# Filler products on TensorE in two waits, an expert's weights in two transfers, and an earlier expert stage in odd sections of a Mamba and expert block

## The chip, the cores and the metric
The kernel runs on one core of one Trainium2 chip. The metric is the device time of one execution in microseconds; the median of the runs counts. All arithmetic is fp32.

## The reference, cut to what matters
x is 4 batches of 1024 tokens of 256 values. c is 4 x 256 and gives six modulation vectors for each batch.

```python
mod = (silu(c) @ wmod).reshape(4, 6, 1, 256)         # sa, ca, ga, sb, cb, gb
h = layernorm(x) * (1 + ca) + sa
# "attention": a selective scan (Mamba)
xr = layernorm(h, w, b) @ in_proj_w                  # 256 -> 2 x 512: xs, res
xs = silu(causal_depthwise_conv(xs, 4 taps))
xp = xs @ x_proj_w                                   # dr (128), B (16), C (16)
delta = softplus(dr @ dt_proj_w + dt_proj_b)
state[d, n] = exp(delta * A) * state + delta * B[n] * xs    # along 1024 tokens
y = (sum_n state * C[n] + xs * D) * silu(res)
x = x + ga * (y @ out_proj_w + h)
# expert stage
h = layernorm(x) * (1 + cb) + sb
e = argmax(softmax(gelu(h[last token] @ Wp1 + bp1) @ Wp2 + bp2))     # one expert for a batch
x = x + gb * (h + 0.3 * ((gelu(h @ W1[e] + b1[e]) @ W2[e] + b2[e]) @ Wo + bo))
```

## The kernel before, in words
**Sections and slots.** The 4 x 1024 tokens are eight sections S of 512 tokens, two for each batch. A section has 16 slots, one for each n of the state, and a slot has four positions, one for each block dt of 128 channels: 64 positions in a section. In a slot, ScalarE makes the four exponentials exp(delta * A) into two PSUM banks pA (L678), GpSimd makes delta * B * xs in two instructions of 128x1024 into h (L564, `product`), VectorE runs four scans (L944), TensorE turns three of the four token tiles (`turn`, L1162, into pH), and VectorE adds them, scaled by C, to y (L954, `add_tile`); the fourth tile goes by GpSimd (z, L573) and TensorE (pY, L1170). An exponential waits until the scan two before it has left its bank.

**Steps laid over the slots.** Each engine walks the same positions in program order; tables say at which position of which section a step is issued, and semaphores order the engines among each other. Nothing is moved at run time: an instruction that waits holds all behind it on its engine. `PRE_POS` holds the steps of the next section: ln1 to hn (two layernorms), hnT, in0 to in3, conv0 to conv3 (at 20 to 32, each conv with four products of 512 columns on TensorE, L1248), silu_x at 33 (Silu of 128x2048 on ScalarE), dr, bc, dt, ct, softplus, delta, du. silu_g at 64 + 33 is the Silu of res of the section itself, at position 33 of it; for the last section it is at 28. `POST_POS` holds the steps of a piece (256 tokens) behind the scan, in half sections H = 2S + pos // 32: the A steps (oproj, x1, xh, xhT) of piece a = H - 4 and the B steps (up0, up0b, up0_out, up1, up1b, up1_out, gelu, down, eout, fin) of piece b = H - 5. So the A steps of a piece end (xhT_out at 26 in a first half) just ahead of the half in which its B steps are (7 to 21 in a second half: positions 39 to 53 of the section). In the last section some A steps of batch 3 are added (`EXTRA_POS`); xhT_out of piece (3, 0) is at 33 and the output projection oproj of (3, 1), which waits for it, at 34.

**The expert stage.** up0, up0b, up1 and up1b are four steps of two products of 256 columns each (L1319: h2T with w_1, 16 instructions in all) into one PSUM bank; ScalarE copies each half out with its bias b1 (up0_out, up1_out, L827), then does gelu over 128x1024 (L832). Each of Silu, Gelu and the pair Exp and Ln needs its table in ScalarE; loads stand where the function changes, and `exp_and_ln()` (L671) puts one by hand. `load_expert` (L480 on) reads the chosen expert's number and issues on SyncE w_1 (512 KB), b1, w_2 (512 KB), b2; up0 waits for w_1 and b1 together (s_e1 at 32 for each batch). For batches 0 to 2 it is issued in the loop, for batch 3 in the tail.

**Head and tail.** Before the first slot TensorE does the modulation products (into pY for the first batch, then pA and pq), and then the steps of section 0 (`HEAD_POS`); section 0's chain to the first scan goes hn, hnT, in, conv, dr, dt, bc, and B's rows go through DRAM (brow_d) and come back spread over all partitions (b_bc). VectorE makes modulation vectors beside that; SyncE sends them to DRAM (L406) and fetches pre_row (L408) ahead of B's rows (L423). After the last slot `TAIL` is an order written out by hand: the rest of the A steps, the choice of the expert of batch 3 (sel steps), and then the four pieces of batch 3 through up, gelu, down, eout, fin. There a matmul of fp32 is two instructions of TensorE, as everywhere in this kernel.

## Time and profile before
| | us |
|---|---|
| median of 3 runs (lowest, highest) | 1167.92 (1166.26, 1174.42) |
| profiled execution: its own time | 1172.57 |
| profiled execution: span of the instructions | 1170.8 |
| mean granted clock of TensorE | 0.895 of full speed |
| busy: TensorE, VectorE, ScalarE, GpSimd | 930.1, 1014.8, 718.7, 924.7 |

Times in the views are microseconds from the span's start. The granted clock is TensorE's share of its full 2.4 GHz. "Idle before" names what released the engine, found from semaphores; a row of a window gives the stretch, its length, the busy us (and instructions) of TensorE's matmuls, its weight loads, VectorE, ScalarE and GpSimd, the granted clock, the share of the transfer engines and GB/s; "issue" is a wait whose releaser the profile doesn't show. L12 is line 12 of the kernel before.

### The profile page before, as it was taken

To read this page: it belongs to the slowest core of one execution; us is meant where nothing else is said; L and a number is where in the kernel's file an instruction comes from. 1 tells how busy PE (TensorE), PEld (TensorE's weight loads), DVE (VectorE), ACT (ScalarE), POOL (GpSimd) and SP (SyncE) were. 2 spreads that over 40 slices of the span, in tenths; PEclk is the share of its full clock that TensorE was granted. 3 is DMA by queue.
4 is the path that set the end of the run, shared out by engine and by line. 5 is a ranking of instruction groups with operands and counts; after the bars stand their busy time and mean duration, and the time that the engine had idled before them with its cause. 6 is when DMAs were issued, how large, how long until landed. Compare 5 with 4: busy or idle time off the path is not lost.

```text
span 1170.8 us, 13994 instructions
## 1 busy us (share of the span) xinstructions
PE 930.1 (79%) x4280; PEld 628.8 (54%) x4280; DVE 1014.8 (87%) x1306; ACT 718.7 (61%) x1161; POOL 924.7 (79%) x578
## 2 busy tenths in 40 slices
PE   4978667778688887978888897978888897667778
PEld 1344345435364466636665475636665475555666
DVE  3788989999999899999989999999989799989710
ACT  1464685557546876568666876568666866456342
POOL 5189799979998798869988798879988798769200
PEclk9988887988879898989899898989899898978889
DMA  5023211310153213221143202321133212311011
GB/s 152 9 80 95 81 46 46 117 46 24 45 163 104 83 37 104 90 72 47 55 131 121 84 32 100 99 73 41 56 117 108 83 55 86 126 72 36 1 45 36
DMA packets 64827, 87.79 MB, mean 75 GB/s; under 512 B 15722, under 2 KB 52590, under 8 KB 63726
## 3 DMA queue, kind: packets, MB, share of 16 engines
q1 hardware_dynamic: 61570, 86.89, 23.1%
q8 instruction: 35, 0.57, 0.2%
q10 hardware_dynamic: 3184, 0.02, 0.2%
q14 instruction: 38, 0.31, 0.1%
HBM read 70.80 MB, written 16.09 MB: 74 GB/s over the span
## 4 chain that ended last, share of the span: by engine, by line
PE 42%; DVE 18%; issue 17%; ACT 12%; POOL 9%; ACTq 1%; DMA 0%; DVEq 0%; POOLq 0%; SPq 0%
PE pH L1162 7%; DVE h L944 7%; DVE y L954 6%; PE pp L1235 5%; PE pp L1266 5%; POOL h L564 4%; PE pq L1332 4%; PE pq L1319 3%; PE pq L1374 2%; PE pY L1170 2%; ACT pA L678 2%; PE pp L1248 2%; PE pA L1319 1%; ACT L671 1%; POOL z L573 1%
## 5 line engine op out<-in xcount | busy, mean ns | idle before, releaser
L564 POOL TENSOR_TENSOR h<-du,b_bc 128x1024 f32<-128x1024 f32 x256 | 602.8, 2364 | 81.5 <-PE pH L1162 43.9
L678 ACT ACTIVATE pA<-delta,A_c 128x512 f32<-128x512 f32 x512 | 350.7, 692 | 201.1 <-DVE h L944 200.1
L1162 PE MATMUL pH<-ident,h 128*128 128x128 f32 x1536 | 258.4, 297 | 115.8 <-DVE y L954 79.4
L944 DVE TENSOR_TENSOR_SCAN h<-pA,carry,h 128x512 f32<-128x512 f32 x256 | 322.0, 1273 | 12.2 <-ACT pA L678 11.6
L944 DVE TENSOR_TENSOR_SCAN h<-pA,h 128x512 f32<-128x512 f32 x256 | 307.3, 1213 | 27.5 <-ACT pA L678 25.6
L954 DVE SCALAR_TENSOR_TENSOR y<-pH,C_t,y 128x512 f32<-128x512 f32 x384 | 281.2, 732 | 29.4 <-PE pH L1162 28.6
L1162 PEld LDWEIGHTS pH<-ident,h 128*128 128x128 f32 x1536 | 193.7, 152 | 205.4 <-DVE y L954 110.3
L573 POOL TENSOR_TENSOR z<-h,c_bc 128x512 f32<-128x512 f32 x128 | 163.0, 1273 | 47.8 <-DVE h L944 47.8
L1235 PE MATMUL pp<-hnT,w_in 128*128 128x512 f32 x248 | 124.6, 613 | 7.6 <-ACT hnT L725 4.1
L1248 PE MATMUL pp<-xpre,diag_w 128*128 128x512 f32 x224 | 108.5, 594 | 0.0
L1170 PEld LDWEIGHTS pY<-ident,z 128*128 128x128 f32 x512 | 69.2, 153 | 50.1 <-issue 28.1
L1170 PE MATMUL pY<-ident,z 128*128 128x128 f32 x512 | 85.6, 294 | 12.5 <-POOL z L573 12.5
L1266 PE MATMUL pp<-xs,w_x 128*128 128x512 f32 (+1 forms) x120 | 71.6, 741 | 20.6 <-ACT xs L768 20.6
L1319 PE MATMUL pq<-h2T,w 128*128 128x256 f32 x192 | 58.2, 432 | 9.1 <-ACT h2T L860 3.8
L1332 PE MATMUL pq<-g,w 128*128 128x256 f32 x192 | 59.4, 449 | 3.7 <-ACT g L832 3.7
L1235 PEld LDWEIGHTS pp<-hnT,w_in 128*128 128x128 f32 x248 | 42.5, 197 | 32.0 <-issue 22.1
L1266 PEld LDWEIGHTS pp<-xs,w_x 128*128 128x128 f32 (+1 forms) x120 | 22.4, 204 | 55.7 <-issue 53.9
L1319 PEld LDWEIGHTS pq<-h2T,w 128*128 128x128 f32 x192 | 38.0, 215 | 21.3 <-ACT h2T L860 7.3
L1374 PE MATMUL pq<-w_out,yg_c 128*128 128x256 f32 x176 | 45.5, 386 | 3.7 <-DVE x L1071 3.7
L1248 PEld LDWEIGHTS pp<-xpre,diag_w 128*128 128x128 f32 x224 | 37.3, 190 | 20.0 <-issue 19.7
L1332 PEld LDWEIGHTS pq<-g,w 128*128 128x128 f32 x192 | 39.8, 224 | 14.0 <-ACT g L832 9.0
L743 ACT COPY sres<-pp 128x512 f32<-128x512 f32 x32 | 18.7, 585 | 44.4 <-PE pp L1235 44.3
(214 smaller groups left out, 1192.1 us busy)
## 6 DMA issues: line engine op xcount, KB each, us to landing
b_bc<-brow_d SPq DMA_DIRECT2D x64, 512.0 KB, 3.7
c_bc<-crow_d SPq DMA_DIRECT2D x64, 128.0 KB, 4.0
yg_d<-yg_s SPq DMA_DIRECT2D x7, 1024.0 KB, 4.2
yg_c<-yg_d SPq DMA_DIRECT2D x12, 512.0 KB, 5.6
w<-in_L_ffn_W SPq DMA_DIRECT2D x8, 512.0 KB, 4.0
x_t<-in_L_attn_x SPq DMA_DIRECT2D x7, 512.0 KB, 4.3
hx_d<-x_t SPq DMA_DIRECT2D x7, 512.0 KB, 2.9
hx_c<-hx_d SPq DMA_DIRECT2D x12, 256.0 KB, 5.5
```

The lines of the kernel that those rows point to most:

```text
L564: gp.tensor_tensor(h[:, i % HB, two, :], du[:, S % 2, two, :], b_bc[:, i // 2 % 2, i % 2:i % 2 + 1, :].to_broadcast((P, 2, TL)), ALU.mult) ...
L573: gp.tensor_tensor(z[:, j % ZB, :, :], h[:, j % HB, :, LA * P:], c_bc[:, j // 2 % 2, j % 2:j % 2 + 1, :].to_broadcast((P, KI, P)), ALU.mul ...
L678: nc.scalar.activation(exp_place(i, dt), delta[:, S % 2, dt, :], ACT.Exp, scale=A_c[:, dt, n:n + 1]).then_inc(s_dA, 1)
L944: nc.vector.tensor_tensor_scan(h[:, i % HB, dt, :], exp_place(i, dt), h[:, i % HB, dt, :], first, ALU.mult, ALU.add).then_inc(s_scan, 1)
L954: nc.vector.scalar_tensor_tensor(y[:, S % 2, lt, :], pH[(NV * j + lt) % 2][:, :], C_t[:, S % 2, lt, n:n + 1], y[:, S % 2, lt, :], ALU.mult ...
L1162: last = nc.tensor.transpose(pH[(NV * j + lt) % 2][:, dt * P:(dt + 1) * P], h[:, j % HB, dt, lt * P:(lt + 1) * P], ident[:, :])
L1170: last = nc.tensor.matmul(pY[:, dt * P:(dt + 1) * P], z[:, j % ZB, dt, :], ident[:, :], start=False, stop=(j % NS == NS - 1), is_transpose ...
L1235: last = nc.tensor.matmul(bank_of(k, name)[:, :], w_in[:, kd, part + kk * P:part + (kk + 1) * P], hnT[:, kd, :], start=(kd == 0), stop=(kd ...
L1248: last = nc.tensor.matmul(bank_of(k, name)[:, :], diag_w[:, kk, tap, :], xpre[:, kk, tap:tap + TL], start=(tap == 0), stop=(tap == KC - 1))
L1266: last = nc.tensor.matmul(bank_of(k, name)[0:rows, :], w_x[:, kk, cols], xs[:, kk, :], start=(kk == 0), stop=(kk == KI - 1))
L1319: last = nc.tensor.matmul(bk(step[:3])[:, (kk % 2) * CH:(kk % 2 + 1) * CH], w_1[:, kd, kk * P:(kk + 1) * P], w.h2T[:, kd, :], start=(kd == ...
L1332: last = nc.tensor.matmul(bk("down")[:, kd * CH:(kd + 1) * CH], w_2[:, kk, kd * P:(kd + 1) * P], w.g[:, kk, :], start=(kk == 0), stop=(kk ...
```

## The change
Five edits. (1) After the modulation products, TensorE does five products of 512 columns of ident with loaded weights into pY, and nothing reads them. (2) In the tail, ahead of up0 of piece (3, 3), it does four such products, after the first operation of the choice of the expert. (3) w_1 is fetched in two transfers of half the columns each, with b1 between them; up0 waits for the first half and b1, up1 also for the second half (s_e1h). (4) For the B steps of the second halves of odd sections (3, 5 and 7), up0 to up1_out move from positions 39 to 43 to 27 to 31, right behind xhT_out of the same piece, and gelu from 44 to 33; down and what follows stay. (5) In sections 3 and 5 the table load behind silu_g is left out, as gelu follows.

```diff
--- before.py
+++ after.py
@@ -68,6 +68,10 @@
     dict(up0=7, up0b=8, up0_out=9, up1=9, up1b=10, up1_out=11, gelu=12, down=14, downa=15, downb=16, downc=17, down_out=18,
          eout=19, eoutb=20, fin=21, oproj=22, oproja=23, oprojb=24, oprojc=25, x1=26, x1_rs=27, xh=29, xhT=30, xhT_out=31),
 )
+
+
+EARLY_POS = dict(up0=27, up0b=28, up0_out=29, up1=29, up1b=30, up1_out=31)
+ODD_POS = dict({s: at for s, at in POST_POS[1].items() if s not in EARLY_POS}, gelu=1)
 
 
 EXTRA_POS = {(3, 0): dict(oproj=22, oproja=23, oprojb=24, oprojc=25, x1=27, x1_rs=28, xh=30, xhT=32, xhT_out=33),
@@ -233,6 +237,7 @@
 
         s_x, s_prow, s_pch, s_pst, s_prs, s_hm, s_hn = (sem("s_x"), sem("s_prow"), sem("s_pch"), sem("s_pst"),
                                                         sem("s_prs"), sem("s_hm"), sem("s_hn"))
+        s_e1h = sem("s_e1h")
         s_nrm, s_yl, s_hl = sem("s_nrm"), sem("s_yl"), sem("s_hl")
         s_hxm, s_hx, s_hxd, s_move, s_pp, s_ppf = (sem("s_hxm"), sem("s_hx"), sem("s_hxd"), sem("s_move"), sem("s_pp"),
                                                    sem("s_ppf"))
@@ -303,16 +308,20 @@
 
         def post_steps(S, pos):
             H, table, pos2 = 2 * S + pos // 32, POST_POS[pos // 32], pos % 32
+            if H % 4 == 3:
+                table = ODD_POS
             a, b = H - 4, H - 5
             out_ = []
             if H % 4 == 1:
                 out_ += [(s, (H // 4,)) for s in PREP_POS if PREP_POS[s] == pos2]
             if b >= 0:
-                out_ += [(s, B_ORDER[b]) for s in B_STEPS if table[s] == pos2]
+                out_ += [(s, B_ORDER[b]) for s in B_STEPS if table.get(s) == pos2]
             if S == NSEC - 1:
                 out_ += [(s, piece) for piece, at in EXTRA_POS.items() for s in at if at[s] == pos]
             if 0 <= a < len(B_ORDER) - 5:
-                out_ += [(s, B_ORDER[a]) for s in A_STEPS + (SEL_STEPS if a % 4 == 0 else ()) if table[s] == pos2]
+                out_ += [(s, B_ORDER[a]) for s in A_STEPS + (SEL_STEPS if a % 4 == 0 else ()) if table.get(s) == pos2]
+            if H % 4 == 2 and b >= 0:
+                out_ += [(s, B_ORDER[b + 1]) for s in B_STEPS if EARLY_POS.get(s) == pos2]
             return out_
 
 
@@ -485,8 +494,10 @@
                 sp.wait_ge(s_si, b + 1)
                 e = sp.value_load(sel_i[0:1, 0:1], min_val=0, max_val=NE - 1)
                 wait(sp, s_upo, 8 * b)
-                sp.dma_start(w_1[:, :, :], W1[ds(e, 1), :, :].rearrange("e (k p) f -> p (e k) f", p=P)).then_inc(s_e1, 16)
-                sp.dma_start(b1_c[:, :], b1[ds(e, 1), :].rearrange("e (k p) -> p (e k)", p=P)).then_inc(s_e1, 16)
+                for half, done in ((slice(0, F // 2), s_e1), (slice(F // 2, F), s_e1h)):
+                    sp.dma_start(w_1[:, :, half], W1[ds(e, 1), :, half].rearrange("e (k p) f -> p (e k) f", p=P)).then_inc(done, 16)
+                    if done is s_e1:
+                        sp.dma_start(b1_c[:, :], b1[ds(e, 1), :].rearrange("e (k p) -> p (e k)", p=P)).then_inc(s_e1, 16)
                 wait(sp, s_dno, 4 * b)
                 sp.dma_start(w_2[:, :, :], W2[ds(e, 1), :, :].rearrange("e (k p) f -> p (e k) f", p=P)).then_inc(s_e2, 16)
                 sp.dma_start(b2_c[:, :], b2[ds(e, 1), :].rearrange("e (k p) -> p (e k)", p=P)).then_inc(s_e2, 16)
@@ -769,7 +780,8 @@
                 if step == "silu_g":
                     act.wait_ge(s_ppf, emptied(k, "res3"))
                     nc.scalar.activation(sres[:, k % 2, :, :], sres[:, k % 2, :, :], ACT.Silu).then_inc(s_sres, 1)
-                    exp_and_ln()
+                    if not (k % 2 == 1 and 3 <= k < NSEC - 1):
+                        exp_and_ln()
                 if step == "dr_out":
                     act.wait_ge(s_pp, filled(k, b))
                     nc.scalar.copy(dr, bank_of(k, b)[:, :]).then_inc(s_ppf, 1)
@@ -1315,6 +1327,7 @@
                             pe.wait_ge(s_sch, 10 * b + 1)
                     if kk == 2:
                         pe.wait_ge(s_upo, 2 * m if tail else 2 * m + 1)
+                        pe.wait_ge(s_e1h, 16 * (b + 1))
                     for kd in range(KD):
                         last = nc.tensor.matmul(bk(step[:3])[:, (kk % 2) * CH:(kk % 2 + 1) * CH],
                                                 w_1[:, kd, kk * P:(kk + 1) * P], w.h2T[:, kd, :],
@@ -1398,6 +1411,11 @@
                     pe.wait_ge(s_nav, b + 1)
                     nc.tensor.matmul(bk("sel1")[0:1, 0:NE], nav[:, :], w_p2[:, :], start=True, stop=True).then_inc(s_s1, 1)
 
+            def keep_warm(src, n):
+
+                for _ in range(n):
+                    nc.tensor.matmul(pY[:, :], ident[:, :], src, start=True, stop=True)
+
             pe.wait_ge(s_cs, 1)
             pe.wait_ge(s_wm, 16)
             for kk in range(KD):
@@ -1413,6 +1431,8 @@
                             last = nc.tensor.matmul(mod_banks[i][0:NB, :], c_T[:, kk, :], wm[:, kk, i * 512:(i + 1) * 512],
                                                     start=(kk == 0), stop=(kk == KD - 1))
                         last.then_inc(s_mod, 1)
+                    pe.wait_ge(s_prow0, 2)
+                    keep_warm(wm[:, 0, 0:TL], 5)
                 for step, k in pre_steps(-1, pos):
                     pre(step, k)
             for i in range(SLOTS):
@@ -1426,6 +1446,9 @@
                 for p in range(4):
                     scan_part(i, p)
             for step, piece in TAIL:
+                if (step, piece) == ("up0", (NB - 1, 3)):
+                    pe.wait_ge(s_sch, 10 * (NB - 1) + 1)
+                    keep_warm(w_in[:, 0, 0:TL], 4)
                 post(step, piece, True)
```

## Rows read from the trace of the kernel before
**Rows 1.** Page, part 1: busy us of each engine, its share, its instructions.
```profile
PE 930.1 (79%) x4280; PEld 628.8 (54%) x4280; DVE 1014.8 (87%) x1306; ACT 718.7 (61%) x1161; POOL 924.7 (79%) x578
```

**Rows 2.** Waits of VectorE in 67 to 1100 us: us, times, longest.
```profile
DVE h L944 <- ACT pA L678: 37.2, 47, 3.1
```

**Rows 3.** Windows: section 1, slots 10 and 11; section 3, slots 7, 10, 11.
```profile
271.25:277.93 6.68, 3.47 (x28) 2.78 (x27) 6.68 (x9) 6.59 (x11) 6.68 (x5) 0.86 0.15 61
277.93:286.30 8.37, 6.45 (x23) 3.45 (x21) 8.34 (x16) 5.17 (x9) 8.37 (x6) 0.70 0.08 30
...
501.01:507.68 6.67, 5.60 (x26) 2.94 (x24) 6.67 (x8) 3.97 (x7) 6.67 (x4) 1.00 0.48 140
...
527.96:535.52 7.56, 7.10 (x44) 5.55 (x43) 6.97 (x9) 7.54 (x15) 5.89 (x4) 1.00 0.24 76
535.52:545.40 9.88, 6.68 (x23) 4.39 (x22) 8.46 (x15) 9.03 (x12) 9.88 (x8) 0.84 0.03 10
```

**Rows 4.** Chain of work to the first scan: start, us, what.
```profile
28.26 6.36 PE pH L1235 x8
34.62 3.43 PE pp L1235 x8
...
57.28 4.23 DMA b_bc<-brow_d
```

**Rows 5.** Chain of work at the end.
```profile
1119.09 5.59 issue
1124.68 6.01 PE pA L1319 x16
...
1138.84 3.45 PE pA L1319 x16
```

**Rows 6.** Timeline of the start: start, us, engine, line, operation, idle before.
```profile
25.33 1.97 PE L1225 MATMUL pp<-ident,hn 128*128 128x128 f32 x8 [4.19 <-ACT hn L715]
...
52.98 0.35 SPq L408 DMA_DIRECT2D pre_row<-mods_d  x1
...
61.83 3.26 DVE L1038 TENSOR_TENSOR du<-delta,xs 128x1024 f32<-128x1024 f32 x1
...
65.01 2.32 DVE L944 TENSOR_TENSOR_SCAN h<-pA,h 128x512 f32<-128x512 f32 x2
```

**Rows 7.** Windows at both ends, columns as above.
```profile
20.10:23.40 3.30, 1.03 (x3) 0.09 (x1) 1.48 (x9) 0.20 (x1) 2.40 (x7) 1.00 0.00 0
...
30.30:33.60 3.30, 3.30 (x6) 1.22 (x5) 2.13 (x6) 0.59 (x1) 1.04 (x1) 0.50 0.00 0
...
1122.60:1126.00 3.40, 1.32 (x3) 1.17 (x4) 0.00 (x0) 0.00 (x0) 0.00 (x0) 0.50 0.82 220
```

**Rows 8.** Transfers, 1115 to 1127 us: rates in slices of 0.3 us; b1's issue to landing.
```profile
GB/s 0 0 0 0 0 0 0 0 0 0 0 0 0 0 0 0 0 0 0 7 259 403 396 423 255 62 86 79 113 150 161 331 372 332 319 332 232 68 0 0
...
b_c<-in_L_ffn_b SPq DMA_DIRECT2D x1, 2.0 KB, 4.4
```

**Rows 9.** Timeline of TensorE, section 3, slot 6.
```profile
496.85 2.74 PE L1248 MATMUL pp<-xpre,diag_w 128*128 128x512 f32 x6
```

**Rows 10.** Timeline of ScalarE, section 3, slots 7, 8 and 11.
```profile
505.33 0.69 ACT L678 ACTIVATE pA<-delta,A_c 128x512 f32<-128x512 f32 x1 [1.14 <-DVE h L944]
...
515.91 1.28 ACT L671 ACT_TABLE_LOAD   x1
518.93 0.69 ACT L678 ACTIVATE pA<-delta,A_c 128x512 f32<-128x512 f32 x1 [1.74 <-DVE h L944]
...
535.50 1.28 ACT L832 ACT_TABLE_LOAD   x1
536.80 1.06 ACT L832 ACTIVATE g<-g 128x1024 f32<-128x1024 f32 x1
```

**Rows 11.** Timeline of VectorE, section 7, slots 8 and 11.
```profile
1042.70 0.75 DVE L954 SCALAR_TENSOR_TENSOR y<-pH,C_t,y 128x512 f32<-128x512 f32 x1 [2.10 <-PE pH L1162]
...
1063.65 1.28 DVE L944 TENSOR_TENSOR_SCAN h<-pA,carry,h 128x512 f32<-128x512 f32 x1 [2.05 <-ACT pA L678]
```

## The prediction
> **What bounds the kernel now.** I read the busy times of the engines first, then who waits for whom between the first and the last scan, then the length of single slots, and at last the chains of work of the two ends, which have rules of their own.
>
> VectorE is busy 1014.8 us of 1170.8, more than any other engine [rows 1]. In the loop its longest waits are for the exponentials of ScalarE, 37.2 us in all [rows 2], and behind them those for transposes of TensorE: the loop is VectorE's chain of scans, and another engine is worth only what it adds to these waits. A slot without extras takes 6.68 us, and VectorE is busy for all of it; slot 11 of section 1, which has the statistics of the next section but no expert stage, takes 8.37 us, again full. Section 3 has the same two slots with up0, up1 and gelu in them: 7.56 and 9.88 us, with VectorE idle 0.6 and 1.4 us of them [rows 3]. Sections 5 and 7 are like 3 in form, but 7 has no stages of a next section. Before the first scan the chain runs through TensorE's matmuls, ScalarE, a transfer and GpSimd [rows 4]; after the last scan it is TensorE alone, with one hole [rows 5].
>
> **Head: five products of 512 columns.** Ahead of the transposes of hn, at 25.33, TensorE is idle for 4.19 us, so its last product of the modulation ends at 21.1 [rows 6]. The granted clock is 1.00 in 20.1 to 23.4, where TensorE worked for only 1.03 us, and 0.50 (1.2 of 2.4 GHz) in 30.3 to 33.6 [rows 7]. At the low level eight passes of L1235 took 6.36 us, at the high one the next eight took 3.43 us [rows 4]: 0.43 us a pass. A 512-column product is two passes, so five are 10 x 0.43 = 4.3 us. They start as the modulation ends, wait for nothing that is late (VectorE has read pY long before), and end at 25.4, when hn is ready: cost 0 to 0.1 us, hidden in the hole of 4.2 us. If the clock then stays up, the passes of in2 and in3 give back 6.36 - 3.43 = 2.9 us and the eight transposes about half of their 1.98: some 3.5 us earlier at conv, dr and bc.
> What is late next? SyncE. The transfers of B's rows are issued at 55.48, after ScalarE's copy; but SyncE first has to send pre_row at 52.98, which waits for the modulation of VectorE [rows 6], and VectorE works without a gap from 31.4 us to the end of it, on its own part of section 1 and the two convolutions that it does itself. So these transfers go out at about 53.35 and b_bc lands 2.1 us earlier, at 59.4 [rows 4]. Second, the last du product of VectorE took 3.26 us, beside GpSimd's first product [rows 6]. Its inputs come 3.5 us earlier, so it ends near 59.7, about when GpSimd starts. The first scan, at 65.01, waited for it [rows 6]; now it waits for GpSimd's first product, 59.5 + 2.36 = 61.9. **Head: -3.1 us**, from 0 (the clock falls all the same) to -3.5.
>
> **Tail: four products, and w_1 in two transfers.** TensorE waits 5.59 us for the expert of the last batch (from 1119.09), and then up0 and up1 take 6.01 us, where the next stage of the same 16 passes takes 3.45 [rows 5]. What ends the wait isn't w_1 but the small b1 transfer: issued behind w_1, it takes 4.4 us to land, which is the moment at which TensorE goes on, while the rates show the 512 KB of w_1 through by 1122.6 [rows 8]. After the change b1 stands behind half the bytes. 256 KB less at about 400 GB/s [rows 8] is 0.6 us; up0 starts at about 1124.1. The second half is needed 1.7 us later, and at the same rate it lands 0.7 us behind b1: hidden. SyncE's issue of it (0.4 us) delays w_2, which is first used at 1135: hidden. In the three loads within the loop up0 comes tens of us later; there the extra issue only stands before fetch_b, and GpSimd waited for b_bc once in the whole span, at the start: 0.
> The four products are 8 x 0.43 = 3.4 us, from 1119.1 to 1122.5, again inside the wait. Then 1.6 us are idle. In the trace the clock is at 0.50 from 1122.6 on, behind the hole in which TensorE did nothing, and at the start it fell behind 1.03 us of work in 3.30 [rows 7]; a hole of 1.6 us amid full work is shorter than both, so I take it to stay at 1.00. up0 and up1 then give back 6.01 - 3.45 = 2.6 us. Behind them everything is one chain on TensorE. **Tail: -0.6 - 2.5 = -3.1 us**, from 0 to -3.7.
>
> **Sections 3 and 5: up at 27 to 31, gelu at 33.** *Gain:* slots 10 and 11 lose up0_out, up1_out and the gelu with its two table loads. I take them to fall to the lengths of section 1: 7.56 - 6.68 = 0.9 and 9.88 - 8.37 = 1.5, together -2.4 us [rows 3]; the end where nothing comes back is 0.
> *Cost in slot 7:* TensorE is busy 5.60 of 6.67 us there [rows 3], and little less in slot 6, and gets 16 more passes, 3.45 us. In order, from the end of conv2b at 498.6 (four of the six passes that start at 496.85 [rows 9]): up0 0.86, conv2c 0.86, up0b 0.86, two groups of four transposes 0.86, conv3 0.86, up1 0.86, transposes 0.43, conv3b 1.71, up1b 0.86, which gives 506.7. The transposes in between reach VectorE in time, or 0.3 us late. Behind up1b, ScalarE adds up1_out (0.84) and only then does the exponential of the next slot, which ran at 505.33: it ends at 508.4, and its scan, which started at 507.68 (the end of the slot in [rows 3]), starts at 508.55 [rows 10]. Cost +0.9 us; the ends are 0 and all of 3.45 + 2 x 0.84 = 5.1.
> *Cost in slot 8:* ScalarE does load, silu_x, silu_g, load until 517.2 and then idles 1.74 us until 518.93; that exponential (0.69) is used at the first scan of slot 9, 521.29, so ScalarE has 520.6 - 517.2 = 3.4 us to spare [rows 10]. The exp load after silu_g goes, and gelu comes with a load on either side: every Gelu and every Silu of the trace that follows an exponential has its load, and I find none of one behind the other. The addition is 1.06 + 1.28 = 2.3 us (1.06 if they share a table), hidden with 1.1 us left; slot 8 is VectorE's with its two layernorm passes. Cost 0; if that cover were gone, +2.3.
> A page prices this differently. By the Trainium skill (ScalarE: Activation LUTs, What ACT_TABLE_LOAD costs) a switch is a load of 1.28 us and a drain of 1.38. The trace agrees with the load, but shows no drain: gelu starts 1.30 us after its load did [rows 10]. By the page the one added switch would be 1.38 us longer than the sum has it and outlast the spare time by 0.3 us, twice.
> **Sections 3 and 5: 2 x (0.9 - 2.4) = -3.0 us**, from -4.8 to +5.4.
>
> **Section 7.** There are no conv steps beside up, so slot 7 costs nothing. But at 33 gelu now stands on ScalarE ahead of xhT_out of piece (3, 0), with both its loads, 3.6 us; on TensorE the output projection of (3, 1) waits for that, the transposes of VectorE stand behind it, and VectorE already waits 2.10 us for them [rows 11]. Nothing covers it: +3.6 (less 1 if up keeps the clock up, which was 0.50 there). In slot 11 the wait of 2.05 us behind gelu goes [rows 11]. **Section 7: +1.5 us**, from -2.0 to +3.6.
>
> Sum: -3.1 - 3.1 - 3.0 + 1.5 = -7.7 us. The profiled execution took 1172.57, so 1164.9; the median of the runs stands 4.65 lower, which gives 1160.2.
>
> **Rivals.**
> (a) *The products don't hold the clock.* Against it is the length of the holes, for it that the trace shows falls behind stretches with some work in them. Head -0.1, tail -0.6: the sum is -2.2, or 1165.8. The Trainium skill (TensorE: Matmul & The Clock Gate, Part 1) says that the gate's rhythm isn't tied to the kernel's start, so that the place of a switch varies between runs; by that one end may hold and the other not.
> (b) *Slower: TensorE becomes the bound at 27 to 31.* Conv and up together fill slots 6 and 7; each hand-over (up0b, up0_out, up1, up1b, up1_out, then the exponential) is a wait in the order of both engines. If all 5.1 us of the stage lie on the path in three sections, it is 15.3 + 3.6 against gains of 3.1 + 3.1 + 4.8 + 2.0: +5.9, or 1173.8. It turns slower from 3.1 us a section. Against it: the exponentials of slot 7 have 0.5 to 1.1 us of slack each [rows 10], and the clock was 1.00 in both slots.
> (c) *The moved stage is covered wholly.* Slot 7 costs nothing, and in section 7 the clock and the slack absorb gelu: -3.1 - 3.1 - 4.8 - 1.3 = -12.3, or 1155.6. For it: VectorE's own work fills slots 6 to 8. Against: the single-file order on ScalarE.
>
> **How the numbers follow.** Chances: forecast 0.56, (a) 0.16, (b) 0.11, (c) 0.15, else 0.02. A measurement here tells apart about 1%, 11.7 us. Of these only (c) and the best of the forecast reach 1156.2, and only something beyond (b) reaches 1179.6: faster 0.15, same 0.82, slower 0.03. The range runs from just below (c) to above (a), 1153 to 1168.5, and leaves (b) out.
>
> **What would show it.** Granted clock 1.00 from 23 to 34 us, and from 1122 to 1130; first scan at about 61.9; TensorE's hole before L1319 of the last batch ending at 1124 minus the shift, and its 16 passes in 3.5 us. In sections 3 and 5 slot 7 at 7.5 us, slot 8 unchanged at 13.6, slots 10 and 11 at 6.7 and 8.4; in section 7 slot 8 at 12. Wrong would make me: a clock that falls in the shorter holes, VectorE waiting over 2 us for TensorE in slot 7, or slot 11 still at 9.9 for a reason that section 1 doesn't have.

## The result and the profile after

The changed kernel takes 1162.38 us (median of 11 runs, 1160.01 to 1167.07) where the kernel before takes 1170.3 (11 runs, 1166.09 to 1174.42). The ratio is 0.9941 with a 95% interval of 0.992 to 0.9962: 6.9 us less, by more than the uncertainty and by less than 1%. The prediction said 1160.2, or 7.7 us less than the median that it started from, 1167.92 of three runs. The 11 runs put the kernel before 2.4 us higher and the changed one 2.2 us above 1160.2, so it is the difference that is close. Of its four terms one (sections 3 and 5) came out as said. The start gave less and section 7 cost more, each with one step of the working wrong, and the end gave more. Which steps, the rows below show. Lines (L1417) are those of the kernel that the row is from.

The profiled execution of after took 1161.62 us, and its span is 1159.8 us. The page's first part has the busy us, the share and the instructions of each engine (before: [rows 1]):

```profile
PE 931.7 (80%) x4298; PEld 631.7 (54%) x4298; DVE 1012.3 (87%) x1306; ACT 716.1 (62%) x1159; POOL 924.5 (80%) x578
```

TensorE has 18 more instructions, the passes of nine 512-column products. ScalarE has two less: in sections 3 and 5 one load went, and the run with that load put back, below, is less than 0.1 us longer in its slot. So hardly anything of the gain is work saved; it is in waits and in TensorE's clock.

The span is 11.0 us shorter. Here is where. A section is taken from its first scan to that of the next, section 7 to the end of its last scan. There are two profiled executions of each kernel; the second pair ran later, as experiments:

| stretch | first pair, us | second pair, us | forecast |
|---|---|---|---|
| to the first scan | 65.01 to 63.03: -2.0 | 65.69 to 63.15: -2.5 | -3.1 |
| sections 0, 1, 2 | -0.3, +0.2, -1.9 | -1.2, 0, 0 | 0 |
| section 3 | 131.72 to 128.54: -3.2 | 131.69 to 130.19: -1.5 | -1.5 |
| section 4 | -0.5 | -2.2 | 0 |
| section 5 | 132.08 to 129.87: -2.2 | 132.08 to 130.67: -1.4 | -1.5 |
| section 6 | +1.4 | +1.4 | 0 |
| section 7 | 125.06 to 127.28: +2.2 | 125.06 to 127.24: +2.2 | +1.5 |
| behind the last scan | 74.66 to 69.98: -4.7 | 74.65 to 69.55: -5.1 | -3.1 |
| sum | -11.0 | -10.4 | -7.7 |

Both pairs differ by more than the 6.9 us of the ratio; the 11 runs of one kernel lie 7 to 8 us apart, and a pair is only two of them. The stretches judge the steps; the ratio judges the total.

**The start.** The window from 23 to 34 us of after (before, the clock was at 0.50 at 30.3 [rows 7]), and TensorE there:

```profile
23.00:34.00 11.00, 9.49 (x29) 4.39 (x28) 4.47 (x15) 5.28 (x9) 8.17 (x15) 1.00 0.00 0
```

```profile
20.30 4.56 PE L1417 MATMUL pY<-h,ident 128*128 128x512 f32 x10
25.18 1.09 PE L1237 MATMUL pp<-ident,hn 128*128 128x128 f32 x8 [0.32 <-ACT hn L726]
27.46 3.67 PE L1247 MATMUL pH<-hnT,w_in 128*128 128x512 f32 x8 [1.19 <-ACT hnT L736]
```

The five products (ten instructions, or passes, 4.56 us) fill the hole of [rows 6], the clock is at its upper level, and the eight transposes take 1.09 us where they took 1.97, the first eight passes of the input projection 3.67 where they took 6.36 [rows 4]. But the first scan came only 2.0 us earlier. SyncE and VectorE of after, and the transfer of the chain:

```profile
52.82 0.35 SPq L417 DMA_DIRECT2D pre_row<-mods_d  x1
53.22 1.41 SPq L432 DMA_DIRECT2D brow_d<-hn  x1
...
58.35 1.22 DVE L1050 TENSOR_TENSOR du<-delta,xs 128x1024 f32<-128x1024 f32 x1
...
63.03 3.52 DVE L956 TENSOR_TENSOR_SCAN h<-pA,h 128x512 f32<-128x512 f32 x3 [3.46 <-POOL h L575]
```

```profile
56.12 4.33 DMA b_bc<-brow_d
```

B's rows go out at 53.22, as forecast (53.35). But b_bc waits until they have landed in DRAM, and is issued at 56.12, 2.90 us later, where it was 1.80 us before (55.48 to 57.28). It lands at 60.45, not at 59.4. The experiment on the row fetch below shows what holds them up. VectorE has long done the du product by then, in 1.22 us instead of 3.26, and waits 3.46 us for GpSimd's first product.

**Sections 3 and 7.** Windows of after: section 3, slots 7, 8, 10 and 11, then section 7, slots 7, 8 and 11 (before: [rows 3] for three of them; slot 8 of section 3 took 13.6, and those of section 7 took 7.5, 8.9 and 8.8):

```profile
495.34:502.75 7.41, 7.41 (x38) 5.06 (x37) 6.87 (x8) 4.24 (x10) 6.50 (x4) 1.00 0.36 123
502.75:516.59 13.84, 8.51 (x31) 4.45 (x29) 13.80 (x15) 12.37 (x12) 7.95 (x5) 0.75 0.16 47
...
523.27:529.94 6.67, 3.45 (x30) 2.77 (x29) 6.67 (x8) 6.58 (x11) 6.67 (x5) 1.00 0.19 59
529.94:538.32 8.38, 8.18 (x35) 5.49 (x34) 8.35 (x16) 5.10 (x9) 8.38 (x7) 0.80 0.13 34
...
1018.26:1027.12 8.86, 6.12 (x27) 5.19 (x28) 7.06 (x9) 6.29 (x12) 7.90 (x8) 0.61 0.30 101
1027.12:1039.81 12.69, 4.35 (x19) 3.56 (x18) 6.79 (x7) 8.71 (x12) 5.59 (x4) 0.73 0.17 52
...
1056.44:1063.11 6.67, 6.52 (x32) 5.15 (x31) 6.67 (x8) 2.77 (x5) 6.59 (x8) 0.75 0.29 95
```

In section 3, slot 7 is 0.74 us longer and slot 8 0.2, and slots 10 and 11 have fallen to the 6.68 and 8.37 of section 1 [rows 3], with VectorE full. That is -1.5 us, as worked out. What ScalarE does around slot 8 of section 3 (start, us, operation, idle before):

```profile
501.30 0.84 ACT L839 ACTIVATE g<-pq,b_c 128x256 f32<-128x256 f32 x2 [2.78 <-PE pq L1332]
502.02 0.69 ACT L689 ACTIVATE pA<-delta,A_c 128x512 f32<-128x512 f32 x1
...
510.99 1.28 ACT L844 ACT_TABLE_LOAD   x1
512.28 1.06 ACT L844 ACTIVATE g<-g 128x1024 f32<-128x1024 f32 x1
513.36 1.28 ACT L682 ACT_TABLE_LOAD   x1
514.65 0.69 ACT L689 ACTIVATE pA<-delta,A_c 128x512 f32<-128x512 f32 x1
```

The exponential of slot 8 stands behind the additions of up1_out, as forecast, and VectorE enters that slot with a wait of 0.27 us for it. Gelu has a load on either side, also behind Silu; each function starts 1.29 us after its load did.

In section 7, slot 8 is 3.8 us longer (forecast 3.6), slot 11 is 2.1 shorter (2.05), and slot 7 is 1.4 longer, which was forecast at nothing. TensorE and then VectorE of section 7:

```profile
1021.00 2.07 PE L1332 MATMUL pq<-h2T,w 128*128 128x256 f32 x4 [4.25 <-ACT g L839]
...
1036.21 2.05 PE L1387 MATMUL pp<-w_out,delta 128*128 128x256 f32 x4 [8.34 <-ACT hm L872]
```

```profile
1039.14 0.75 DVE L966 SCALAR_TENSOR_TENSOR y<-pH,C_t,y 128x512 f32<-128x512 f32 x1 [5.89 <-PE pH L1174]
```

At 1021.00 up1 has waited 4.25 us for up0_out, which stands on ScalarE behind the Silu of res (silu_g), its two loads and an exponential. This hand-over, from TensorE to ScalarE and back, is the one that I didn't look for. At 1036.21 the output projection has waited for gelu ahead of xhT_out, and VectorE's wait of 2.10 us [rows 11] is now one of 5.89. The other slots of the section gave back some of it: against before, slots 0, 1 and 4 sum to -0.3, slot 9 is 0.3 shorter and slot 12 0.2.

**The end.** TensorE and SyncE of after, then the window of up0 and up1:

```profile
1112.08 3.60 PE L1417 MATMUL pY<-w_in,ident 128*128 128x512 f32 x8
1112.76 0.40 SPq L498 DMA_DIRECT2D w<-in_L_ffn_W  x1
1113.38 0.38 SPq L500 DMA_DIRECT2D b_c<-in_L_ffn_b  x1
...
1115.79 1.97 PE L1332 MATMUL pA<-xpre,w 128*128 128x256 f32 x8
1118.12 1.96 PE L1332 MATMUL pA<-xpre,w 128*128 128x256 f32 x8 [0.37 <-DMA w<-in_L_ffn_W]
1121.11 3.69 PE L1332 MATMUL pA<-xpre,w 128*128 128x256 f32 x16 [0.58 <-ACT h L839]
```

```profile
1115.60:1119.80 4.20, 3.72 (x17) 2.96 (x17) 0.12 (x1) 0.84 (x2) 0.00 (x0) 1.00 0.81 244
```

From the issue of w_1 to up0 of the batch's second piece it is 8.35 us (1112.76 to 1121.11), where it was 12.11; in the second pair 12.09 and 7.92. The first half of w_1 and b1 are there 3.03 us after the issue instead of 5.09, so that the products (to 1115.68) leave no hole to speak of, and the clock stays at 1.00: 16 passes take 3.93 us instead of 6.01 [rows 5]. The second half of w_1 is 0.37 us late here, and not at all in the second execution. Two smaller gains stand outside this stretch: w_1 is issued 22.9 us after the last scan instead of 23.5, and from the second piece's up0 to the end it is 38.7 us instead of 39.1.

### The profile page after: what moved, and what is told of

The parts are those of the page before. It is cut to its first block, busy times and chain, and to the rows that moved or that the text cites. A ratio compares the mean times of both kernels' runs of the same rounds, so it can differ in the third digit from the quotient of the medians.

```text
span 1159.8 us, 14056 instructions
## 1 busy us (share of the span) xinstructions
PE 931.7 (80%) x4298; PEld 631.7 (54%) x4298; DVE 1012.3 (87%) x1306; ACT 716.1 (62%) x1159; POOL 924.5 (80%) x578
## 4 chain that ended last, share of the span: by engine, by line
PE 43%; DVE 19%; issue 16%; ACT 11%; POOL 8%; DMA 1%; ACTq 1%; DVEq 0%; SPq 0%; POOLq 0%
DVE h L956 8%; PE pH L1174 8%; DVE y L966 6%; PE pp L1247 6%; PE pp L1278 4%; POOL h L575 4%; PE pp L1260 4%; PE pq L1345 4%; PE pq L1387 3%; PE pY L1182 2%; PE pq L1332 2%; ACT pA L689 2%; PE pq L1360 1%; POOL z L584 1%; ACT L682 1%
## 5 line engine op out<-in xcount | busy, mean ns | idle before, releaser
L1174 PE MATMUL pH<-ident,h 128*128 128x128 f32 x1536 | 255.0, 295 | 106.6 <-DVE y L966 71.1
L966 DVE SCALAR_TENSOR_TENSOR y<-pH,C_t,y 128x512 f32<-128x512 f32 x384 | 279.7, 728 | 31.6 <-PE pH L1174 30.8
L1332 PEld LDWEIGHTS pq<-h2T,w 128*128 128x128 f32 x192 | 38.9, 218 | 28.8 <-ACT g L839 10.4
```

The lines of the kernel that those rows point to most:

```text
L966: nc.vector.scalar_tensor_tensor(y[:, S % 2, lt, :], pH[(NV * j + lt) % 2][:, :], C_t[:, S % 2, lt, n:n + 1], y[:, S % 2, lt, :], ALU.mult ...
L1174: last = nc.tensor.transpose(pH[(NV * j + lt) % 2][:, dt * P:(dt + 1) * P], h[:, j % HB, dt, lt * P:(lt + 1) * P], ident[:, :])
L1332: last = nc.tensor.matmul(bk(step[:3])[:, (kk % 2) * CH:(kk % 2 + 1) * CH], w_1[:, kd, kk * P:(kk + 1) * P], w.h2T[:, kd, :], start=(kd == ...
```

## The experiments

Ratios are against the kernel before. Their intervals are about 0.2% to 0.3% on either side and overlap with that of after in every case. So a run's rows decide, and its ratio only limits what can be claimed. Each edit is made to the changed kernel. The theory to test is that of the prediction, amended by the profile: the products hold TensorE's clock; SyncE's fetch of pre_row keeps back part of the head, which I put down to the long issue behind it; b1's earlier landing is what the split is worth; and section 7 has two separate costs. The rival at each end is that the clock or the transfer would have come out the same without the edit, and in section 7 that there is only one cost, gelu's.

### No products at the start

```diff
-                    pe.wait_ge(s_prow0, 2)
-                    keep_warm(wm[:, 0, 0:TL], 5)
```

> The changed kernel without the five products of the head. Theory (the products hold the clock through the hole before the transposes of hn): the granted clock is 0.50 between about 23 and 34 us again, the first eight instructions of in_proj take over 5.5 us instead of 3.67, and the first scan starts 2.0 us later than with them, near 65.0 us; the time is 2 us above the changed kernel, so a ratio to the kernel before of about 0.996. Rival (the first scan came earlier for another reason, such as a different start of the input transfers): first scan within 0.5 us of 63.0 and the clock as in the changed kernel.

Median 1164.44, ratio 0.9937 (0.9921 to 0.9953). TensorE's first eight passes of the input projection, then SyncE and VectorE:

```profile
27.96 5.48 PE L1247 MATMUL pH<-hnT,w_in 128*128 128x512 f32 x8 [0.96 <-ACT hnT L736]
```

```profile
54.30 0.31 SPq L432 DMA_DIRECT2D brow_d<-hn  x1
...
56.10 0.34 SPq L441 DMA_DIRECT2D b_bc<-brow_d  x1
...
60.65 3.27 DVE L1050 TENSOR_TENSOR du<-delta,xs 128x1024 f32<-128x1024 f32 x1
...
63.84 2.32 DVE L956 TENSOR_TENSOR_SCAN h<-pA,h 128x512 f32<-128x512 f32 x2
```

The eight passes take 5.48 us against 3.67, the clock is at 0.50 from 24.8 to 31.6 again, and the convolutions come 2.3 us later. So the products do hold the clock. Yet the first scan, at 63.84, is only 0.8 us later than with them, not the 2.0 expected; the nine profiled executions that have the products, and pre_row in its old place, have it at 62.2 to 63.4, so the gain is 0.4 to 1.6 us. B's rows are issued 1.1 us later than in after, at 54.30, but b_bc at 56.10 against 56.12. What the products bring is that the du product is out of GpSimd's way, no more. Behind the first scan nothing of it can be told: the end of section 0 comes at 191.4 us here, and at 189.6 to 192.0 with the products.

### The row fetch behind B's rows

```diff
@@ after the first transfers of the modulation
-            sp.wait_ge(s_modw, 16)
-            sp.dma_start(pre_row[:, 2 * D:3 * D], ...).then_inc(s_prow, 16)
...
             fetch_b(1)
+            sp.wait_ge(s_modw, 16)
+            sp.dma_start(pre_row[:, 2 * D:3 * D], ...).then_inc(s_prow, 16)
```

> The changed kernel with the fetch of pre_row issued behind the first transfers of B's rows instead of ahead of them. Theory (the head gained 2.0 us and not 3.1, since the transfer of B's rows stands right behind pre_row on SyncE and its issue then takes 1.4 us instead of 0.31): the issue takes 0.3 us at about 52.0, b_bc lands at about 58.2 instead of 60.46, and the first scan waits for the du products instead: 61 to 61.7 instead of 63.03. Rival (the issue takes 1.4 us for a reason of its own, such as the copy of ScalarE or the transfers of the modulation): b_bc lands after 59.5 and the first scan is after 62.3.

Median 1162.85, ratio 0.9931 (0.9906 to 0.9956). SyncE and VectorE:

```profile
52.06 0.32 SPq L430 DMA_DIRECT2D brow_d<-hn  x1
...
53.87 0.34 SPq L439 DMA_DIRECT2D b_bc<-brow_d  x1
...
58.41 3.27 DVE L1050 TENSOR_TENSOR du<-delta,xs 128x1024 f32<-128x1024 f32 x1
61.59 2.33 DVE L956 TENSOR_TENSOR_SCAN h<-pA,h 128x512 f32<-128x512 f32 x2
```

Without pre_row's fetch ahead of B's rows, b_bc goes out 2.3 us earlier and the first scan is at 61.59 instead of 63.03. That is the missing part of the head term: with 1.4 us more the head is at -3.4. Then du is beside GpSimd again (3.27 us) and sets the end. Against the other executions with pre_row ahead (62.2 to 63.4) the gain is 0.6 to 1.8 us, and the ratio doesn't show it.

The length of the issue, 0.32 us here and 1.41 in after, looks like the cause, but isn't. SyncE of the run with section 7 as it was (below), which has the same start as after:

```profile
53.19 0.42 SPq L432 DMA_DIRECT2D brow_d<-hn  x1
...
56.06 0.34 SPq L441 DMA_DIRECT2D b_bc<-brow_d  x1
```

The issue takes 0.42 us, and b_bc still goes out 2.87 us behind it. Of the nine executions with this start, four show 0.42 us for the issue and five 1.05 to 1.41, and b_bc follows 2.8 to 3.2 us behind it in all of them. It follows after 1.8 us where B's rows are issued 1.6 us or more behind pre_row, or ahead of it. So what counts is when B's rows land: pre_row lands 2.9 us after its issue (52.82 in after), and rows issued right behind it land no sooner than about then.

### No products at the end

```diff
-                if (step, piece) == ("up0", (NB - 1, 3)):
-                    pe.wait_ge(s_sch, 10 * (NB - 1) + 1)
-                    keep_warm(w_in[:, 0, 0:TL], 4)
```

> The changed kernel without the four products of the tail; the two transfers of the first weights stay. Theory (the products hold the clock over a hole of 3.7 us): the clock falls behind the hole, up0 and up1 of the last batch's first piece take 5.5 to 6 us of work instead of 3.9, and the chain from the issue of w_1 to the first up step of the second piece (8.35 us in the changed kernel) takes 9.8 to 10.9. Rival (the two transfers shorten the hole so much that the clock would hold anyway): that chain stays at 8.3 to 8.7 us and the products are worth nothing.

Median 1165.26, ratio 0.9949 (0.9929 to 0.9968). TensorE and a window in it:

```profile
1116.56 6.34 PE L1332 MATMUL pA<-xpre,w 128*128 128x256 f32 x16 [3.57 <-issue]
```

```profile
1117.00:1120.00 3.00, 3.00 (x8) 2.37 (x8) 0.00 (x0) 0.00 (x0) 0.00 (x0) 0.50 0.85 269
```

A hole of 3.57 us, the clock at 0.50, 6.34 us for 16 passes; from the issue of w_1 to the second piece's up0 it is 10.42 us against 8.35. The products are worth 2.1 us here; the split alone had brought 12.11 down to 10.42.

### w_1 in one transfer, with four products and with six

```diff
-                for half, done in ((slice(0, F // 2), s_e1), (slice(F // 2, F), s_e1h)):
-                    sp.dma_start(w_1[:, :, half], ...).then_inc(done, 16)
-                    if done is s_e1:
-                        sp.dma_start(b1_c[:, :], ...).then_inc(s_e1, 16)
+                sp.dma_start(w_1[:, :, :], ...).then_inc(s_e1, 16)
+                sp.dma_start(b1_c[:, :], ...).then_inc(s_e1, 16)
...
-                        pe.wait_ge(s_e1h, 16 * (b + 1))
```

> The changed kernel with w_1 in one transfer again, the products kept. Theory (b1 stands behind all 512 KB of w_1, and two transfers bring its landing forward by 2 us): up0 starts 5.0 us after w_1's issue instead of 3.03, the hole behind the four products is 1.6 to 2.3 us, the clock stays at 1.00 and up0 and up1 take 3.5 us; the chain from w_1's issue to the second piece's up is 9.2 to 9.6 us instead of 8.35. Rival (landing times vary by that much anyway, the split is worth 0.6 us or less): 8.9 us or less. If the clock falls in the longer hole, the chain is over 10.5 us.

Median 1165.79, ratio 0.9953 (0.9929 to 0.9978). TensorE and a window in its second row:

```profile
1113.03 3.60 PE L1414 MATMUL pY<-w_in,ident 128*128 128x512 f32 x8
1118.54 5.38 PE L1329 MATMUL pA<-xpre,w 128*128 128x256 f32 x16 [1.91 <-issue]
```

```profile
1118.60:1120.20 1.60, 1.60 (x5) 1.25 (x6) 0.00 (x0) 0.00 (x0) 0.00 (x0) 0.54 1.01 327
```

up0 starts 4.84 us after the issue, 1.8 later than with the split, and behind the products is a hole of 1.91 us. I had expected the clock to hold over it. It was at 0.54 in the first 1.6 us of the passes that follow: 5.38 us for the 16 passes, and 11.24 for the stretch that takes 8.35. To see whether the clock is the cause, the same kernel with more products:

```diff
-                    keep_warm(w_in[:, 0, 0:TL], 4)
+                    keep_warm(w_in[:, 0, 0:TL], 6)
```

> w_1 in one transfer as in the run one_w1, but six products in the tail instead of four, which fill 5.1 of the 5.4 us from the end of the preceding matmuls to up0. Theory (with four products the clock fell in the 1.9 us that were left idle, which cost 1.9 us over the eight matmul instructions and more that ran at the low level): granted clock 1.00 through up0 and up1, these take 3.5 us instead of 5.2, and the chain from w_1's issue to the second piece's up is 9.3 to 9.7 us instead of 11.23. Rival (the matmuls were slow for another reason, such as the weights' transfers running beside them): the chain stays over 10.5 us.

One execution, 1164.82:

```profile
1119.33 3.62 PE L1329 MATMUL pA<-xpre,w 128*128 128x256 f32 x16
```

The six products take 5.32 us from 1114.18 on and leave no hole. The 16 passes take 3.62 us, the stretch 9.11. Of the 2.1 us that it is shorter, 0.4 are b1, which landed earlier this time (up0 starts 4.48 us after the issue); the rest is the 16 passes. The transfers are the same and run beside them as before; only the idle time is gone. So the clock was the cause.

### b1 ahead of w_1

```diff
+                sp.dma_start(b1_c[:, :], ...).then_inc(s_e1, 16)
                 for half, done in ((slice(0, F // 2), s_e1), (slice(F // 2, F), s_e1h)):
                     sp.dma_start(w_1[:, :, half], ...).then_inc(done, 16)
-                    if done is s_e1:
-                        sp.dma_start(b1_c[:, :], ...).then_inc(s_e1, 16)
```

> The changed kernel with b1 issued ahead of both halves of w_1. Theory (the small transfer is slow only because it stands behind the large one): up0 of the last batch starts when the first half lands, 3.0 to 3.4 us after the first issue, the second half is issued without a wait in between and lands under 5.0 instead of 5.24 us, and the chain from the first issue to the second piece's up is 8.0 to 8.4 us (8.35 in the changed kernel): no gain that can be timed. Rival (b1's many small packets are slow wherever they stand, and hold up what follows): the first half lands over 4 us after the first issue, and the chain is over 9 us.

Median 1162.09, ratio 0.9924 (0.9894 to 0.9954). TensorE, with b1 issued at 1113.48 and w_1 at 1114.11:

```profile
1116.89 3.89 PE L1331 MATMUL pA<-xpre,w 128*128 128x256 f32 x16 [0.49 <-issue]
```

up0 starts 3.41 us after the first issue, 2.79 after that of w_1, and the second half is late by 0.2 us at most. From the first issue it is 8.3 us to the second piece's up0, nothing against 8.35. Landing times say why. With nothing ahead of it b1 takes 2.1 us to land here; behind 256 KB it takes 2.3 us in after, and lands 0.3 us behind the half of w_1; behind 512 KB it took 3.7 to 4.4 us (one_w1_six, one_w1, [rows 8]). So behind half the bytes the small transfer has almost nothing left to lose.

### Section 7 as it was, and with only the moved stage

```diff
-            if H % 4 == 3:
+            if H % 4 == 3 and S < NSEC - 1:
...
-            if H % 4 == 2 and b >= 0:
+            if H % 4 == 2 and b >= 0 and S < NSEC - 1:
```

> The changed kernel with section 7 as before (up at 39 to 43, gelu at 44). Theory (in section 7 the moved stage costs on balance: VectorE waits 5.9 us for transposes behind gelu in slot 8, and 1.4 us in slot 7, for 2.1 us less in slot 11): slots 7, 8 and 11 go back to 7.5, 8.9 and 8.8 us from 8.9, 12.7 and 6.7, section 7 lasts about 125 instead of 127.3 us, and the ratio to the kernel before falls by 0.002 to 0.003 against the changed kernel's 0.9941. Rival (the long slot comes from the throttled clock or a neighbour, not from gelu's place): slot 8 stays over 11 us.

Median 1161.92, ratio 0.9913 (0.9892 to 0.9934). Slots 7 and 8 of section 7:

```profile
1020.13:1027.61 7.48, 3.33 (x15) 2.94 (x16) 6.76 (x10) 5.35 (x8) 7.24 (x8) 0.51 0.35 120
1027.61:1036.49 8.88, 4.40 (x18) 3.47 (x17) 6.78 (x9) 4.67 (x9) 6.20 (x4) 0.68 0.22 71
```

They and slot 11 (8.8) are those of before, and the section takes 125.16 us against 127.28. To part the two costs, only gelu goes back to place 44:

```diff
-                table = ODD_POS
+                table = ODD_POS if S < NSEC - 1 else dict(ODD_POS, gelu=12)
```

> The changed kernel with gelu of section 7 back at position 44 and up0 to up1_out left at 27 to 31. Theory (two separate costs in section 7: gelu ahead of xhT_out makes slot 8 3.8 us longer, and up1 behind up0_out, which stands behind silu_g and its loads on ScalarE, makes slot 7 1.4 us longer): slot 7 stays at 8.9 us, slot 8 goes back to 8.9, slot 11 to 8.0 to 8.8, and section 7 lasts 126 to 126.8 us. Rival (both come from the same late chain): slot 7 goes back to 7.5 with slot 8.

One execution, 1164.26; slots 7, 8 and 11 of section 7:

```profile
1022.67:1031.53 8.86, 6.13 (x27) 5.21 (x28) 7.05 (x10) 6.29 (x12) 7.91 (x8) 0.61 0.31 102
1031.53:1040.42 8.89, 4.33 (x18) 3.54 (x17) 6.79 (x7) 5.08 (x9) 5.59 (x4) 0.81 0.22 75
...
1057.05:1065.48 8.43, 6.50 (x32) 5.11 (x31) 6.78 (x8) 5.39 (x10) 8.35 (x9) 0.78 0.22 76
```

There are two costs that don't touch each other: up costs slot 7 its 1.4 us wherever gelu stands, and gelu at 33 costs slot 8 3.8 us and gives back 1.8 in slot 11. But the section takes 125.24 us, below the 126 to 126.8 expected, and only 0.1 more than with the stage in its old place (125.16). The 1.4 us come back where up no longer is or ends sooner: slot 9 takes 8.34 us instead of 8.94, slot 11 8.43 instead of 8.83, slot 12 6.67 instead of 7.02. So the net cost of section 7 is gelu's place alone.

Both kernels show one more thing. With gelu at 44 the issue of w_1 comes 23.5 us after the last scan, as before; with gelu at 33 it is 22.9. The windows from 4.05 to 5.95 us behind the last scan, in after and then in the kernel with only the moved stage:

```profile
1093.90:1095.80 1.90, 1.46 (x12) 1.07 (x11) 1.29 (x2) 1.34 (x2) 0.00 (x0) 1.00 0.00 0
```

```profile
1096.27:1098.17 1.90, 1.88 (x9) 1.51 (x8) 0.92 (x2) 1.00 (x2) 0.00 (x0) 0.50 0.00 0
```

TensorE's clock is back at 1.00 some 4 us behind the last scan in all nine executions with gelu at 33, and some 6 us behind it in the five with gelu at 44, those of before among them. So section 7's net cost of 2.2 is 1.6 of the whole kernel. Why the clock rises sooner stays open.

### The load behind silu_g put back

```diff
-                    if not (k % 2 == 1 and 3 <= k < NSEC - 1):
-                        exp_and_ln()
+                    exp_and_ln()
```

> The changed kernel with the load of the table for Exp and Ln put back behind silu_g in sections 3 and 5, so that ScalarE has 1.28 us more between VectorE's scans in slot 8. Theory (ScalarE has spare time in slot 8, VectorE bounds it): in the changed kernel the exponential of the next slot starts at 514.65 and could start 1.2 us later, so slot 8 grows from 13.8 us by 0 to 0.3 in each of the two sections and the time doesn't change. Rival (every us of ScalarE in slot 8 is on the path): slot 8 becomes 15.1 us in both sections and the kernel 2.6 us slower.

Median 1163.4, ratio 0.9931 (0.9908 to 0.9955). Slot 8 of section 3 took 13.91 us against 13.84. That is another 1.28 us on ScalarE, and less than 0.1 in the slot: ScalarE has time to spare there, as the prediction worked out.

### Both kernels once more

> The kernel before, once more. Theory (the profiled execution of the kernel before was colder in the head than usual: the low clock lasted from 23.4 to 33.7 us, so that the first scan came at 65.01, while the changed kernel without the head's products had it at 63.84): the first scan lies at 63.5 to 65.1 and the section lengths differ by 1 to 3 us in sections 2 to 6 from those of the first profile. Rival (the start is fixed, and the difference belongs to the changed kernel): first scan at 65.0 and every section within 0.3 us.

> The changed kernel, once more. Theory: with the products the start doesn't depend on the clock's course: first scan within 62.9 to 63.5, slot 7 of sections 3 and 5 at 7.4, slots 10 and 11 at 6.7 and 8.4, slots 7 and 8 of section 7 at 8.2 to 8.9 and 12.7, the chain from w_1's issue to the second piece's up at 7.9 to 8.4 us; the lengths of sections 2, 4 and 6, which the change doesn't touch, differ by up to 3 us from the first profile. Rival: the head's or the tail's gain is missing in this execution.

1173.17 and 1162.72 us. Their stretches are the second pair of the table above. My expectation for before, that its sections would move about from run to run, was wrong: all eight agree with the first profile to 0.05 us. Its first scan, at 65.69, lay above the 63.5 to 65.1 expected. The two profiles of the changed kernel do differ, by 1.9 us in section 2 and 1.65 in sections 3 and 4, and so do edits of it in sections that no edit touches. Slot 3 of section 1, first in after_again, then in the kernel with only the moved stage:

```profile
212.74:219.42 6.68, 6.61 (x35) 4.03 (x34) 6.68 (x9) 3.77 (x7) 6.68 (x5) 1.00 0.35 109
```

```profile
212.00:220.82 8.82, 8.55 (x26) 4.98 (x27) 6.98 (x8) 3.64 (x7) 8.01 (x5) 0.68 0.36 125
```

Same code, same work: 6.68 us at a clock of 1.00, 8.82 at 0.68, with TensorE busy for nearly all of either. Section 1 takes 121.8 us there and 125.4 here, of which this slot is 2.1 and slot 14 1.4.

### What was best of each

Section 7 as it was, pre_row behind B's rows, and b1 ahead of w_1, in one kernel.

> The changed kernel with three edits: section 7 as before, pre_row behind B's rows, b1 ahead of both halves of w_1. Theory: the gains add, 2.9 us of section 7 and 1.3 to 2.0 us of the head, so 4 to 5 us below the changed kernel, a ratio to the kernel before of about 0.9905. Rival (what the head gives is lost again in section 0, where GpSimd is busy nearly throughout): section 0 grows by what the first scan gains, and the ratio stays at 0.9925 or above.

Median 1160.84, ratio 0.9912 (0.9889 to 0.9934); first scan at 61.75. By the ratios it is 3.4 us below the changed kernel, where 4 to 5 were expected, and the intervals overlap. It is no better than section 7's undoing alone (0.9913). Whether the other two edits are worth their 1.4 us can't be said from the total.

## Why the prediction came out as it did, step by step

The mechanisms of all four terms are there, and none of the rivals came true. The difference of 0.8 us between forecast and ratio is smaller than its uncertainty (2.5 us either way). That it is so small is in part luck, since larger errors cancelled: the start gave 0.6 to 1.1 us less than forecast and section 7 cost 0.7 more, while the end gave 1.6 to 2.0 more, and 1.1 to 2.0 came in sections that the change doesn't touch.

- **Head, -3.1 forecast, -2.0 and -2.5 measured.** Products hidden, clock up, convolutions earlier, du product early: as said. The step that failed is "these transfers go out at about 53.35 and b_bc lands 2.1 us earlier". They go out at 53.22, but right behind pre_row they take 2.90 us until b_bc can be issued, not 1.80, so b_bc lands only 1.06 us earlier. Taking pre_row's fetch from ahead of them gives 1.4 us, as late_row shows. I counted when SyncE is free of the instruction ahead in its queue, and not when the transfer of that instruction is done.
- **Tail, -3.1 forecast, -3.76 and -4.2 measured** from w_1's issue to the second piece. The term of the split was mis-sized: -0.6 by bytes over rate, -1.8 to -2.1 measured (5.09 or 4.84 us to 3.03), and -1.4 for the b1 that landed soonest (4.48). Bytes over rate fits w_1 itself, which lands 0.7 us sooner as a half (3.4 to 2.7 us after its issue). The small transfer behind it lands 1.1 to 2.1 us sooner after its issue, and why it is so slow behind 512 KB stays open. The clock term was -2.5 and is 3.93 for 6.01, -2.1. Right besides, but for 0.37 us in one of the two executions, is that the second half is hidden. The step "a hole of 1.6 us amid full work is shorter than both, so I take it to stay at 1.00" wasn't put to the test by the change, since only 0.1 us was left of the hole; with w_1 in one transfer a hole of 1.91 us did fell it, so that without the larger gain of the split the clock term would have been in doubt. The forecast had nothing for a further 0.6 us ahead of w_1's issue, where the clock rises sooner behind the last scan, and 0.3 behind the second piece's up0, which every kernel with the split has and the two with w_1 in one transfer don't; the cause of the 0.3 stays open.
- **Sections 3 and 5, -3.0 forecast, -3.0 measured** slot by slot in each: slot 7 +0.74 for 0.9, slot 8 +0.2 for 0, slots 10 and 11 as section 1 has them. What section 3 gained beyond that in the first pair (1.7 us, in slots 0, 2 and 3) and section 5 (0.7) is gone in the second pair, so it isn't the moved stage's. Rival (b) would have shown 3 us and more in slot 7. Of ScalarE's tables, the Trainium skill (ScalarE: Activation LUTs, What ACT_TABLE_LOAD costs) has a drain of 1.38 us beside each load of 1.28. The trace agrees with the load, but shows no drain: Gelu starts 1.29 us after its load, and the load behind it 0.02 us after Gelu's end.
- **Section 7, +1.5 forecast, +2.2 measured.** Slot 8 (+3.8 for 3.6) and slot 11 (-2.1) are right. The step that failed is "There are no conv steps beside up, so slot 7 costs nothing": it costs 1.4, by the hand-over up0 to up0_out to up1. ScalarE is busy with Silu and its loads when up0_out is due. I had looked for that wait in sections 3 and 5, and here only at TensorE's load. The sum also left out what the move frees in slots 9 and 12. The run with only the moved stage shows that this and slot 11 make up for slot 7, so what the section loses is gelu's place: 3.8 us in slot 8 against 1.8 in slot 11.
- **What no step had:** sections that the change doesn't touch moved by -2.2 to +1.4 us, with another clock at the same place in them (slot 0 of section 4 took 7.19 us at 0.73 and 6.55 at 0.85 in the second pair; slot 0 of section 6 6.46 at 0.84 and 7.28 at 0.74). In the first pair they sum to -1.1, in the second to -2.0. It isn't all scatter. Section 6 lasts 130.5 us in both profiles of before and 131.9 to 132.0 in eleven of the twelve profiles of the changed kernel and its edits (130.9 in late_row). Section 3 comes in two lengths, 128.5 us in four of the twelve and 130.2 in eight. So part of it comes with the change and part differs between executions. The rows show another clock there, but not what sets its course: that stays open. The Trainium skill (TensorE: Matmul & The Clock Gate, Part 1) holds that the gate's rhythm isn't tied to the kernel's start; before's two profiles, with the same sections to 0.05 us, show no such drift within one kernel, those of the changed ones do.

## What to carry to other kernels

Unused matmuls in a known wait of TensorE keep its clock up. They are worth most where the chain of matmuls that follows sets the end: 2.1 us here at the end, and 0.8 at the start, where a transfer was late next. Shorten the wait first, then fill it up to its end.

Price each moved step on every engine that hands it on, in each section that it is moved in. One table of places had different neighbourhoods here: the same move gained 1.5 us twice and lost 2.2 once, where gelu came to stand ahead of a step that others wait for.

And when something is brought forward, ask of a queue when the transfer ahead will have landed, and not only when the engine is free to issue the next one.

## What the runs showed of the hardware

- Two small transfers to DRAM (B's and C's rows) had landed 2.8 to 3.2 us after the first was issued where a broadcast fetch (pre_row) had been issued 0.4 us ahead of them in the same queue, and 1.8 us after it where that fetch was 1.6 us or more ahead, or behind them. How long SyncE took for the issue (0.42 us in four executions, 1.05 to 1.41 in five) made no difference to that.
- A transfer of 2 KB (b1, four loads in each execution) landed 3.1 to 4.4 us after its issue behind 512 KB (4.4 in [rows 8]), 2.3 to 3.4 us after it behind 256 KB, and 2.1 to 2.5 us after it ahead of both.
- TensorE's clock was at 0.54 right behind an idle stretch of 1.91 us that followed 3.60 us of full work, and stayed at 1.00 over pauses of 0.1 to 0.6 us.
- With gelu at 33 in section 7 the clock was back at 1.00 some 4 us behind the last scan (nine executions), with gelu at 44 some 6 us behind it (five), though the code from the last scan to the issue of w_1 is the same.
- The same slot of the same code took 6.68 us with the clock at 1.00 and 8.82 us at 0.68, though VectorE is the busiest engine of the kernel.
